# A recommender forward pass: new order on all engines, a step over four bodies, bank pairs by turns

## The edit

The loop has one body more (STEPS + 3), and the order within it is new on VectorE, ScalarE and TensorE; a step's work is spread over bodies n to n + 3. Every pair has semaphores of its own. A table TURNS names for each TensorE stage and pair its bank pair and its place in TensorE's order (stage, pair, body it falls in, bank pair); before a stage writes, `free` waits until the stage that had the bank pair before has been read. The first norm is done by 32 ScalarE activations of 128 x 64 per step, with scale and bias per partition, and no longer by two VectorE operations per pair. GpSimd does gathers only: the position add and the offsets are done by VectorE in all steps, and the row sums for the query mask by 16 narrow matmuls per step (`front_sums`) into a side bank, from xT (which has gain and bias in it). The matmuls of V go through the two column halves alternately over quarters of the array. The item chunks that are loaded ahead now take the buffer `held` first.

```diff
+        TURNS = (
+            ("seqT", 0, 0, 1), ("z", 0, 1, 0), ("PT", 1, 1, 1), ("K", 0, 0, 2),
+            ("centre", 0, 2, 3), ("z", 1, 1, 1), ("var", 0, 2, 3), ("seqT", 1, 0, 2),
+            ("V", 0, 0, 0), ("V", 1, 0, 1), ("K", 1, 0, 0), ("tok", 0, 2, 2),
+            ("tok", 1, 2, 1), ("xT", 0, 0, 2), ("x2T", 1, 1, 0), ("Q", 0, 0, 2),
+            ("sums", 0, 0, 3), ("S", 0, 0, 2), ("x2T", 0, 1, 1), ("H", 1, 1, 0),
+            ("xT", 1, 0, 2), ("Q", 1, 0, 1), ("H", 0, 1, 2), ("Y", 1, 1, 0),
+            ("S", 1, 0, 1), ("Y", 0, 1, 2), ("PT", 0, 0, 0), ("sums", 1, 0, 3),
+        )
...
+        def free(eng, stage, i, p):
+
+            if prior[stage, p, i] is not None:
+                was, q, j = prior[stage, p, i]
+                for done in EVICTED[was]:
+                    eng.wait_ge(done[q], j + 1)
...
-                if i - 1 >= DVE_GAINS:
-                    for p in range(PR):
-                        offsets(i - 1, p)
-                    for p in range(PR):
-                        gained(i - 1, p)
+            for i in range(STEPS):
+                for p in range(PR):
+                    gather(i, p)
...
+            def pre_raw(i, p):
+
+                dve.wait_ge(s_gath[p], (i + 1) * (2 * T * 16))
+                if i > 0:
+                    dve.wait_ge(p_seqT[p], i)
+                    dve.wait_ge(s_xn[p], i)
+                dve.tensor_tensor(tiles(seq, p), tiles(emb, p), pos_b, ALU.add).then_inc(s_raw[p], 1)
...
-                dve.tensor_tensor(tiles(xn, p), tiles(seq, p), spread(small(MEAN, p)),
-                                  ALU.subtract).then_inc(s_shift, 1)
-                dve.wait_ge(s_shift, count(i, p))
-                dve.tensor_tensor(tiles(xn, p), tiles(xn, p), spread(small(RSTD, p)),
-                                  ALU.mult).then_inc(s_xn, 1)
...
-                    dve.tensor_reduce(small(XSUM, p), tiles(xg, p), AX.X, ALU.add).then_inc(s_xsum, 1)
...
+            def pre_norm(i, p):
+
+                act.wait_ge(s_nmr, i + 1)
+                act.wait_ge(s_seq[p], i + 1)
+                if i > 0:
+                    act.wait_ge(p_xT[p], i)
+                for u in (2 * p, 2 * p + 1):
+                    for t in range(T):
+                        last = act.activation(xn[:, u, D * t:D * t + D], seq[:, u, D * t:D * t + D], ACT.Identity,
+                                              bias=st[:, NMR, u, t:t + 1], scale=st[:, RSTD, u, t:t + 1])
+                last.then_inc(s_xn[p], 1)
...
+            def front_sums(i, p):
+
+                pe.wait_ge(s_xT[p], i + 1)
+                free(pe, "sums", i, p)
                 for e in range(2):
+                    for j in range(J):
+                        c = T * e + 2 * j
+                        last = mm(sums(p)[:, c:c + 2], xT[:, 2 * p + e, P * j:P * j + P], halves[:, e:e + 2])
+                last.then_inc(p_xs[p], 1)
...
-            for i in range(STEPS + 2):
-                body(i)
+            for n in range(STEPS + 3):
+                body(n)
```

More of the change, by code:

```diff
@@ L50, in sem, with pair @@
             return ctx.enter_context(nc.semaphore(name))
+        def pair(name):
+            return [sem(f"{name}{p}") for p in range(PR)]
         dbl = [ctx.enter_context(nc.psum_tensor(f"dbl{i}", [P, 2 * W], F32)) for i in range(4)]
@@ L54, in build @@
         lo, hi = banks[:4], banks[4:]
-        turned = dbl[2]
         spare = banks[6]
+        side = banks[7]
         ident = sb("ident", [P, P])
@@ L127, in build @@
         s_idx = sem("s_idx")
[L128 to L135, removed]
+        s_gath = pair("s_gath")
+        s_raw = pair("s_raw")
+        s_seq = pair("s_seq")
+        s_stat = pair("s_stat")
+        s_xn = pair("s_xn")
+        s_offs = pair("s_offs")
+        p_seqT = pair("p_seqT")
+        s_seqT = pair("s_seqT")
+        p_K = pair("p_K")
+        s_K = pair("s_K")
+        p_V = pair("p_V")
+        s_V = pair("s_V")
+        p_xT = pair("p_xT")
+        s_xT = pair("s_xT")
+        p_Q = pair("p_Q")
+        s_Q = pair("s_Q")
+        p_xs = pair("p_xs")
+        s_qm = pair("s_qm")
+        p_S_half = pair("p_S_half")
+        p_S = pair("p_S")
+        s_max = pair("s_max")
+        s_S = pair("s_S")
+        s_exp = pair("s_exp")
+        s_esum = pair("s_esum")
+        s_rec = pair("s_rec")
+        s_inv = pair("s_inv")
+        s_P = pair("s_P")
+        p_PT = pair("p_PT")
+        s_PT = pair("s_PT")
+        p_z_half = pair("p_z_half")
+        p_z = pair("p_z")
+        s_z = pair("s_z")
+        s_sq = pair("s_sq")
+        s_ss = pair("s_ss")
+        s_zn = pair("s_zn")
+        p_x2T = pair("p_x2T")
+        s_x2T = pair("s_x2T")
+        p_H = pair("p_H")
+        s_H = pair("s_H")
+        p_Y = pair("p_Y")
+        s_seq2T = pair("s_seq2T")
+        p_seq2 = pair("p_seq2")
+        s_seq2 = pair("s_seq2")
+        s_ksum2 = pair("s_ksum2")
         s_rsq = sem("s_rsq")
@@ L273, in each, with sums @@
             return row.unsqueeze(1).broadcast_to([P, 2 * T, D])
-        gain_b = each(gain_row[:, :])
         pos_b = each(pos2[:, :])
         eye_b = diag_k[:, 0:D].unsqueeze(1).broadcast_to([P, 2 * T, D])
[L278 to L300, removed]
+        SUMS = 2 * LC
+        def sums(p):
+            return side[:, SUMS + 2 * T * p:SUMS + 2 * T * p + 2 * T]
+        TURNS = (
+            ("seqT", 0, 0, 1), ("z", 0, 1, 0), ("PT", 1, 1, 1), ("K", 0, 0, 2),
+            ("centre", 0, 2, 3), ("z", 1, 1, 1), ("var", 0, 2, 3), ("seqT", 1, 0, 2),
[5 rows of a table added]
+        )
+        EVICTED = {
+            "seqT": (s_seqT,), "K": (s_K,), "V": (s_V,), "xT": (s_xT,), "Q": (s_Q,), "S": (s_S,), "PT": (s_PT,),
+            "z": (s_sq, s_z), "x2T": (s_x2T,), "H": (s_H,), "Y": (s_seq2T,), "tok": (s_seq2,),
+            "sums": (s_qm,), "centre": ((c_cen,),), "var": ((c_var,),),
+        }
+        home = {(stage, p): dbl[d] for stage, p, k, d in TURNS}
+        prior = {}
+        holder = {}
+        for n in range(STEPS + max(t[2] for t in TURNS)):
+            for stage, p, k, d in TURNS:
+                if 0 <= n - k < STEPS:
+                    prior[stage, p, n - k] = holder.get(d)
+                    holder[d] = stage, p, n - k
+        def free(eng, stage, i, p):
[3 more added lines that the diff above has]
+                    eng.wait_ge(done[q], j + 1)
         n_const = [0]
@@ L375, in offsets @@
[L375 to L386, removed]
@@ L463, in _, with step @@
             n_rsq = [0]
[L465 to L473, removed]
-                v, y, t = rows_of(VAR), rows_of(RSTD), rows_of(TMP)
-                step(dve.tensor_scalar(y.bitcast(I32), v.bitcast(I32), 1, None, ALU.logical_shift_right))
-                step(dve.tensor_scalar(y.bitcast(I32), y.bitcast(I32), -1.0, RSQRT_MAGIC, ALU.mult, ALU.add))
-                for _ in range(3):
-                    step(dve.tensor_tensor(t, v, y, ALU.mult))
-                    step(dve.scalar_tensor_tensor(out=t, in0=t, scalar=-0.5, in1=y, op0=ALU.mult, op1=ALU.mult))
-                    step(dve.scalar_tensor_tensor(out=y, in0=t, scalar=1.5, in1=y, op0=ALU.add, op1=ALU.mult))
+            def step(ins):
+                n_rsq[0] += 1
+                ins.then_inc(s_rsq, 1)
+                dve.wait_ge(s_rsq, n_rsq[0])
@@ L492, in pre_seq @@
[L492 to L498, removed]
+                dve.wait_ge(s_raw[p], i + 1)
@@ L591, in back_square_sum, with roots, rows_of @@
-            def back_square_sum(i, p):
-                dve.wait_ge(s_sq, count(i, p))
-                dve.tensor_reduce(small(SQ, p), tiles(zsq, p), AX.X, ALU.add).then_inc(s_ss, 1)
-            def back_var(i):
-                dve.wait_ge(s_ss, count(i, PR - 1))
+            def roots(i):
+                first = 0 if i < STEPS else 1 if i - 1 < STEPS else 2
+                over = 3 if i >= 2 else 2 if i >= 1 else 1
+                if first == 0:
+                    dve.wait_ge(s_var, i + 1)
+                if first <= 1 < over:
+                    dve.wait_ge(s_var2, i)
+                if over == 3:
+                    dve.wait_ge(c_var, i - 1)
+                if first == 0 and i > 0:
+                    for p in range(PR):
+                        dve.wait_ge(s_xn[p], i)
+                def rows_of(k):
+                    return st[:, k + first:k + over, :, :].rearrange("p k u t -> p (k u t)")
+                v, y, t = rows_of(VAR), rows_of(RSTD), rows_of(TMP)
+                step(dve.tensor_scalar(y.bitcast(I32), v.bitcast(I32), 1, None, ALU.logical_shift_right))
+                step(dve.tensor_scalar(y.bitcast(I32), y.bitcast(I32), -1.0, RSQRT_MAGIC, ALU.mult, ALU.add))
+                for _ in range(3):
+                    step(dve.tensor_tensor(t, v, y, ALU.mult))
+                    step(dve.scalar_tensor_tensor(out=t, in0=t, scalar=-0.5, in1=y, op0=ALU.mult, op1=ALU.mult))
+                    step(dve.scalar_tensor_tensor(out=y, in0=t, scalar=1.5, in1=y, op0=ALU.add, op1=ALU.mult))
+                if first == 0:
```

(322 more changed lines are left out.)

588 lines of the change are left out of this document (165 added, 423 removed).

## The computation

```python
seq = (item_emb[input_ids] + pos_emb[None]) * mask        # 512 x 64 x 64
for i in range(2):
    q = layernorm(seq, ln1_g[i], ln1_b[i])
    x = mha(q, seq, Wq[i], bq[i], Wk[i], bk[i], Wv[i], bv[i]) + q   # causal, key mask, query mask
    res = layernorm(x, ln2_g[i], ln2_b[i])
    seq = (relu(res @ W1[i] + b1[i]) @ W2[i] + b2[i] + res) * mask
return layernorm(seq, lnf_g, lnf_b)[:, -1, :] @ out_item_emb.T      # 512 x 25000
```

## Where the time went without the edit

| what | value |
|---|---|
| median of three runs | 795.03 us |
| the profiled execution's own time | 794.65 us |
| its span | 792.9 us |
| TensorE busy, 5472 matmuls | 490.5 us (62%) |
| VectorE busy, 965 instructions | 490.3 us (62%) |
| ScalarE busy, 365 instructions | 267.3 us (34%) |
| GpSimd busy, 319 instructions | 357.1 us (45%) |
| chain that ended last, by engine | VectorE 37%, TensorE 33%, DMA 13%, issue 7%, ScalarE 5%, GpSimd 4% |

### Its profile

The page is one execution under the profiler, slowest core; times in us unless marked ns, Lnnn a source line. Parts: engine busy times, 40 slices in busy tenths (PEclk is TensorE's granted clock), DMA queues, the critical chain, the costliest instruction groups (busy, mean ns, idle before and its releaser), DMA issues.

```text
span 792.9 us, 13312 instructions
## 1 busy us (share of the span) xinstructions
PE 490.5 (62%) x5472; PEld 306.7 (39%) x5472; DVE 490.3 (62%) x965; ACT 267.3 (34%) x365; POOL 357.1 (45%) x319
## 2 busy tenths in 40 slices
PE   0027673784676567758848756767463457776763
PEld 0014551661463255346526525625422223332321
DVE  3437978878866877588578687756334354433442
ACT  0014362263144225415523522541231133333432
POOL 6777778788778774775778301130000001001000
PEclk9999597798695879869687877986675569999898
DMA  5687542352350420231132000030000029999998
GB/s 100 26 25 27 25 25 22 23 24 19 24 22 5 27 24 2 22 25 10 15 24 19 1 1 2 2 104 1 1 1 0 1 102 406 398 400 390 397 399 315
DMA packets 27388, 68.51 MB, mean 86 GB/s; under 512 B 8304, under 2 KB 8944, under 8 KB 27328
## 3 DMA queue, kind: packets, MB, share of 16 engines
q0 software_dynamic: 9792, 14.81, 23.0%
q1 hardware_dynamic: 17536, 52.86, 17.2%
HBM read 16.44 MB, written 51.20 MB: 85 GB/s over the span
## 4 chain that ended last, share of the span: by engine, by line
DVE 37%; PE 33%; DMA 13%; issue 7%; ACT 5%; POOL 4%; SPq 1%; DVEq 0%; POOLq 0%; ACTq 0%
PE dbl L963 24%; DMA scores_out<-HT 12%; PE dbl L968 9%; POOL emb L354 4%; DVE xn L540 4%; DVE seq L628 2%; DVE zq L603 2%; DVE seq L497 2%; DVE att L575 2%; DVE st L573 2%; DVE stat L505 2%; DVE seq2T L611 1%; DVE st L581 1%; DVE att L588 1%; DVE st L594 1%
## 5 line engine op out<-in xcount | busy, mean ns | idle before, releaser
L354 POOL DMA_INDIRECT emb<-item_emb,idx x256 | 262.9, 1027 | 80.8 <-issue 76.2
L400 POOL DMA_DIRECT2D emb<-items_t x13 | 7.1, 549 | 165.8 <-PE dbl L963 165.8
L963 PE MATMUL dbl<-emb,att 64*128 64x500 f32 x208 | 53.0, 660 | 19.7 <-DVE KT L754 12.7
L754 DVE COPY KT<-dbl 128x500 f32<-128x500 f32 x25 | 17.0, 679 | 76.6 <-DMA scores_out<-HT 74.3
L963 PE MATMUL dbl<-HT,wbd 64*64 64x512 f32 x128 | 23.6, 818 | 64.1 <-DVE seq2T L611 64.1
L963 PE MATMUL dbl<-placed_emb,att 64*128 64x500 f32 x192 | 48.5, 648 | 22.5 <-DVE KT L754 22.5
L968 PE MATMUL dbl<-ident,seq 128*128 128x128 f32 x128 | 25.0, 359 | 53.1 <-DVE seq L497 53.1
L573 DVE TENSOR_REDUCE st<-dbl 128x16 f32<-128x1024 f32 x16 | 19.5, 1220 | 54.5 <-PE dbl L963 50.8
L818 ACT ACTIVATE seqT<-dbl 128x1024 f32<-128x1024 f32 x16 | 16.4, 1028 | 106.3 <-PE dbl L968 106.3
L373 POOL TENSOR_TENSOR xg<-xn,gain_row 128x1024 f32<-128x1024 f32 x10 | 27.9, 2794 | 48.6 <-DVE xn L543 48.6
L594 DVE TENSOR_REDUCE st<-HT 128x16 f32<-128x1024 f32 x16 | 19.5, 1220 | 40.2 <-ACT HT L833 35.9
(11 more groups left out here) (188 smaller groups left out, 1202.1 us busy)
## 6 DMA issues: line engine op xcount, KB each, us to landing
scores_out<-KT SPq DMA_DIRECT2D x25, 500.0 KB, 5.2
scores_out<-V SPq DMA_DIRECT2D x25, 500.0 KB, 5.7
scores_out<-QT SPq DMA_DIRECT2D x25, 500.0 KB, 6.4
scores_out<-HT SPq DMA_DIRECT2D x25, 500.0 KB, 8.0
emb<-item_emb,idx POOLq DMA_INDIRECT x256
emb<-items_t POOLq DMA_DIRECT2D x13, 250.0 KB, 6.0
placed_emb<-items_t POOLq DMA_DIRECT2D x12, 250.0 KB, 6.2
zq<-tri_c SPq DMA_DIRECT2D x1, 384.0 KB, 3.5
```

The lines of the kernel that those rows point to most:

```text
L354: pool.indirect_dma_start(out=emb[:, u, D * t:D * t + D], out_offset=None, in_=item_emb, in_offset=bass.IndirectOffsetOnAxis(ap=idx[:, col ...
L754: dve.tensor_copy(ost[k * NT + t][:, 0:NB], banks[2 * t][:, 0:NB]).then_inc(o_even, 1)
L963: return pe.matmul(o, l, r, start=start, stop=True, skip_group_check=True)
```

## Measured

Faster: a run takes 18.0% less time than it did.

The changed kernel takes 651.63 us (median of four runs) against 793.59 us for the kernel before beside it: ratio 0.820, 95% interval 0.816 to 0.824.

What follows compares the result with a forecast made beforehand. Waiting in a fixed order, not engine work, was taken to bound the 66 us step. A 55 us period removes 77 us over seven periods, the added body gives back 10: 795 minus 67 is 728 us, range 700 to 775.

Steps and rivals of the forecast that it cites:

- One step takes about 66 us, and no engine fills it: Kernel before: 463.2 us over seven steps; per 66 us VectorE busy 48, TensorE 46, ScalarE 28, the rest waiting.
- Turns and the order across steps named as one mechanism: TensorE writes another bank pair while one is read, and other steps' work goes between dependent stages; no separate sizes.
- VectorE's 42.5 us of work would become 50 through small gaps between some ninety instructions, and so the period 55 us: VectorE per step: work falls from 48 to about 42.5 us, gaps bring 50; period about 55 us, 11 less.
- the 5 us from 50 to 55: Step period: VectorE with gaps was estimated at 50 us, the period then given as about 55 us.
- TensorE stays near 46 us a step: TensorE's busy time per step was to stay near the 46 us scaled from the profile before.
- One more body at the end gives back 10 us: End of the loop: one more body, with a drain that is all dependences, costs about 10 us of the gain.
- the seven periods between the first and the last eviction: Span of the sixteen seqT evictions, 463.2 us before; the shorter period was to remove 77 us there.
- The work taken off VectorE drives the gain: VectorE loses the first norm and row sums, gains position add and offsets: 48 becomes about 42.5 us a step.
- minus 10.4 us, plus 4.9 a step: VectorE per step: 10.4 us off for first norm and row sums, 4.9 us on for position add and offsets.
- Each of the small activations was put at 0.41 us: ScalarE gains 32 small activations a step at 0.41 us each: 13 us, 41 in all, not the limit.
- The final product is unchanged: The final product, after the steps, was forecast not to change.

## Afterwards

### Why the prediction was wrong in size and right in direction

**The main cause.** The kernel before did not lack engine time, it waited; and the waits went away only when two things were done together, the bank turns and the new order (with its new division of work). With the old order and the old division of work, bank pairs by turns alone gained 20 us (774.4 against 794.1 us). With the new order and division, but each stage in a fixed PSUM bank pair, the gain was 40 us (755.5 against 795.2 us). Both together gained 142 us (651.6 against 793.6 us), 82 more than the sum of the two. The reason can be read from TensorE's waits in four steps. In the kernel before it was idle 84.2 us, 30.5 of them until VectorE had copied out the first pair's block output, before the second pair's could go into the same bank pair. With turns alone that wait vanished, and TensorE then stood 22.4 and 26.3 us before the next instructions in the old order whose VectorE operands were not ready, so that it was idle 85.9 us, no less than before. With the new order and division, but fixed banks, it was idle 48.5 us, 44.6 of them until a bank pair had been copied out. Only with both was there a bank to write and an operand that was ready: 15.3 us idle, 11.3 of them for the norm on ScalarE. Of the 21.5 us that a step gained, 17.2 are idle time of TensorE and 4.3 are shorter matmul time, at a higher granted clock. New order and new division were not fully separated: in the new order only the place of the norm was tried both ways, and it is worth 20 us.

**One step takes about 66 us, and no engine fills it: right.** Measured from one copy of OT to another, it was 68.2 us as a mean of four steps (74.7 the first, 65.1 to 66.6 the others), with VectorE busy 49.9 and TensorE 47.1. That the new order would close the gaps was right.

**Turns and the order across steps named as one mechanism: right, but not weighed.** The prediction did not say that either alone would do little (20 us for the turns, 40 for the order and division).

**VectorE's 42.5 us of work would become 50 through small gaps between some ninety instructions, and so the period 55 us: this is the step that failed.** The work itself was forecast well: VectorE was busy 40.9 us a step. The step took 46.7 us, and the remaining 5.8 us are no scatter of small gaps: 4.5 us a step are one wait for the scores (17.9 us in four steps), so that some 1.3 us are left for the gaps, which were put at 7.5. For the 5 us from 50 to 55 the prediction gave no reason, and nothing in the runs answers to them. The reading of the kernel before had a flaw that did less harm: some of its 49.9 us were not work. With GpSimd reduced to gathers in the kernel before, the first operation of the norm, single instances of which had stretched to 3.39 us, took 1.22 us throughout. The Trainium skill, in "SBUF — State Buffer", section "Who interferes with whom", states that a VectorE instruction with two SBUF inputs contends with a GpSimd instruction that reads SBUF; the trace agrees for this operation, 3.39 us beside GpSimd arithmetic and at most 1.23 us without it. By itself that relief was worth 8 us (786.8 against 795.2 us), as the same arithmetic then stood in VectorE's queue.

**TensorE stays near 46 us a step: wrong.** That would have put a floor under the period where it actually came out. TensorE was busy 42.8 us, with 16 narrow products more per step (32 matmuls in the trace). Its granted clock, a mean between the levels of 1.2 and 2.4 GHz, was 0.79 in the four steps before and 0.95 after. With the new division in the old order and fixed banks, as many matmuls per step (664) kept it busy 51.2 us at a clock of 0.78; with the new order and fixed banks, 47.3 us at 0.86. The clock was higher in the kernels in which TensorE stood idle less (31% of the time before, 20% with the new order and fixed banks, 8% after), but the share of idle time alone does not give it: with turns alone it was 0.82 at 32%. A transpose of xn took 405 ns in the middle of the kernel before and 278 ns after. So with shorter waits came shorter matmuls. Of the 12.8 us a step between fixed banks and turns in the new order, 8.3 are idle time of TensorE and 4.5 its busy time (47.3 against 42.8 us); what the clock alone would be worth was not separated.

**One more body at the end gives back 10 us: wrong in sign.** From the last eviction of seqT to the last copy of OT the kernel before took 121.8 us, and the changed kernel 90.7. Counted as the prediction counted, the seven periods between the first and the last eviction gained 114 us and not 77 (463.2 against 349.1 us), and the end gained 31 and did not lose 10: of the 78 us that the forecast was short of the difference of the spans, 37 lie in the period and 41 here. At the end, too, turns and order had to come together: turns alone brought it to 108.2 us, the new order and division with fixed banks to 117.8. The forecast counted bodies, not the waits in them.

**The work taken off VectorE drives the gain: mostly wrong.** The sum was built on it: minus 10.4 us, plus 4.9 a step. With the whole new division in the old order and fixed banks the kernel took 887.6 us, 92 us longer than before: four steps grew by 41.5 us and VectorE's wait for the scores in them from 33.8 to 76.0 us, with ScalarE's norm of 5.4 us a pair in front of copies that TensorE needed. In the new order the norm on ScalarE does gain: with it back on VectorE the kernel took 671.7 us, 20 more. Each of the small activations was put at 0.41 us; they last 0.43 but start about 0.33 us apart (5.40 us for sixteen). With the rest of its work at 25 us and not 28, ScalarE stood at 35.8 us a step and not at 41, and it was not the limit.

**The final product is unchanged: right.** 175.2 and 174.9 us from the last copy of OT to the end.

The Trainium skill, in "Perfetto Trace Analysis", section "Optimization Strategy", says that the same gap repeating on the engine that should be saturated can mean too little room in SBUF or PSUM for the next tile. The trace agrees, with an addition: the repeated wait of 7.6 us a step was of this kind, yet giving the stages other banks in the old order moved it to the next instruction, and TensorE's idle time stayed (84.2 and 85.9 us in four steps).

### What to carry to other kernels

Where engines work in fixed orders and none is busy all the time, a wait that is removed alone turns up at the next instruction whose operand is not ready. Look at the second and third wait behind it before you price the first, and change buffers and order together. In such a forecast take the engine's own work without stretched instructions as the floor, and ask whether TensorE's durations were read at a granted clock that will not stay.

### What had not been expected of the hardware

- TensorE's busy time per step fell from 47.1 to 42.8 us with more matmuls to do (664 a step, 632 before), at a granted clock of 0.95 in place of 0.79.
- Small instructions can be held up as much as large ones beside GpSimd arithmetic: the 128x32 key mask on VectorE, 181 ns as a median, took up to 3.03 us in the kernel before, and at most 182 ns with GpSimd on gathers only.
- The 128 x 64 activations last 432 ns each in the profile, but sixteen in a row take 5.40 us: neighbours overlap.
